# Up-sampling products of a banded filter in groups of 32 rows instead of 64, over four banks

### What is the reference?

```python
x = x + sin(einsum('oc,chw->ohw', W, coord) + b[:, None, None])      # x: (2, 512, 256, 256)
out = x + bias[None, :, None, None]
out = _sep_upfirdn(out, up_filter * 2, up=2, down=1, pad=UP_PAD)     # (2, 512, 512, 512)
out = leaky_relu(out, 0.2) * sqrt(2)
out = _sep_upfirdn(out, down_filter, up=1, down=2, pad=DOWN_PAD)     # (2, 512, 256, 256)
```

### Which lines change?

A group is now 32 rows of the image, so there are 8 groups per image in place of 4. A product takes 32 rows, 128 columns of weights and up to 74 columns of the band. Four products, one in each quarter of TensorE's rows, go to four different banks, and four rounds bring every group to every bank. The up rows stage takes both images of the pair at once (two banks of each), the up columns stage all four banks of `y_ps`. The banks are released by the last round alone, and a stage waits for all four banks ahead of its first round. The finished images (`o_bank`) go to `a_ps` instead of `p_ps`, and the semaphore of ScalarE's copies of the up rows is split in two.

```diff
--- before.py
+++ after.py
@@ -24,9 +24,12 @@
-    GROUPS = H // HALF
+    QUARTER = P // 4
+    QUARTERS = P // QUARTER
     UPW = 138
-    UP_SPAN = [(max(0, P * g - 5), min(UP, P * g + 133), max(0, P * g - 5) + 5 - P * g) for g in range(GROUPS)]
+    UP_SPAN = [(max(0, HALF * g - 5), min(UP, HALF * g + 69), max(0, HALF * g - 5) + 5 - HALF * (g - g % 2))
+               for g in range(H // QUARTER)]
     DNW = 72
     DN_SPAN = [(max(0, HALF * k - 3), min(H, HALF * k + 67), max(0, HALF * k - 3) + 4 - HALF * k) for k in range(UT)]
@@ -152,7 +155,7 @@
         x_summed = [sem(f"x_summed{i}") for i in range(2)]
         a_half = [sem(f"a_half{i}") for i in range(2)]
         a_made = sem("a_made")
-        a_copied = sem("a_copied")
+        a_copied = [sem(f"a_copied{i}") for i in range(2)]
         y_half = [sem(f"y_half{i}") for i in range(2)]
         y_made = sem("y_made")
         y_first_moved = sem("y_first_moved")
@@ -189,7 +192,7 @@
         def o_bank(m):
-            bank = p_ps[:, m % 2, :] if m < IMAGES - 2 else y_ps[:, 2, :]
+            bank = a_ps[:, m % 2, :] if m < IMAGES - 2 else y_ps[:, 2, :]
             return bank.rearrange("p (t h) -> p t h", t=2)
         def a_banks(m):
@@ -370,7 +373,7 @@
                 act.wait_ge(a_made, m + 1)
                 reached(act, y_made, 2 * (m - 3))
-                nc.scalar.copy(a_sb[m % 4][:, :, :], a_banks(m)[:, :, :]).then_inc(a_copied, 1)
+                nc.scalar.copy(a_sb[m % 4][:, :, :], a_banks(m)[:, :, :]).then_inc(a_copied[m % 2], 1)
             def move_y(m, i, moved):
@@ -587,20 +590,28 @@
-            def up_product(bank, data, g, cols, first):
-                lo, hi, start = UP_SPAN[g]
-                rows = slice(g % 2 * HALF, g % 2 * HALF + HALF)
-                return nc.tensor.matmul(bank[:, lo:hi], data[rows, g // 2, cols], up_band[rows, start:start + hi - lo],
-                                        start=first, stop=True, skip_group_check=True)
-            def up_round(even, odd, data, even_cols, odd_cols, first, used=()):
-                for g in range(GROUPS):
-                    bank, cols = (even, even_cols) if g % 2 == 0 else (odd, odd_cols)
-                    last = up_product(bank, data, g, cols, first and g < 2)
-                    if g < len(used):
-                        last.then_inc(used[g][0], -used[g][1])
+            def up_product(bank, data, q, t, cols, first):
+                lo, hi, start = UP_SPAN[QUARTERS * t + q]
+                rows = slice(q * QUARTER, q * QUARTER + QUARTER)
+                return nc.tensor.matmul(bank[:, lo:hi], data[rows, t, cols], up_band[rows, start:start + hi - lo],
+                                        start=first, stop=True, skip_group_check=True, tile_position=(q * QUARTER, 0))
+            def up_round(parts, r, used=(), made=None):
+                order = [(b - r) % QUARTERS for b in range(QUARTERS)]
+                at = 0
+                for t in range(HT):
+                    for b, q in enumerate(order):
+                        bank, data, cols = parts[b]
+                        last = up_product(bank, data, q, t, cols, r == 0 and t == 0)
+                        if at < len(used):
+                            last.then_inc(used[at][0], -used[at][1])
+                        at += 1
+                        if made and t == HT - 1 and b % 2:
+                            last.then_inc(made, 1)
                 return last
             def cols_of(i):
@@ -609,48 +620,43 @@
-            def up_rows_first(m, used=()):
-                pe.wait_ge(x_summed[m % 2], 1)
-                banks = a_banks(m)
-                up_round(banks[:, 0, :], banks[:, 1, :], x_sum[m % SUMS], cols_of(0), cols_of(1), True,
-                         ((x_summed[m % 2], 1), *used)).then_inc(a_half[m % 2], 1)
-            def up_rows_second(m, used=()):
-                pe.wait_ge(a_half[m % 2], 1)
-                banks = a_banks(m)
-                up_round(banks[:, 1, :], banks[:, 0, :], x_sum[m % SUMS], cols_of(1), cols_of(0), False,
-                         ((a_half[m % 2], 1), *used)).then_inc(a_made, 1)
             def up_rows_pair(m, p_there=True, y_there=True):
-                up_rows_first(m)
+                parts = [(a_banks(m + n)[:, i, :], x_sum[(m + n) % SUMS], cols_of(i)) for n in range(2) for i in range(2)]
+                used = []
+                for n in range(2):
+                    pe.wait_ge(x_summed[n], 1)
+                    used.append((x_summed[n], 1))
                 if p_there:
                     pe.wait_ge(p_copied, 2)
-                up_rows_first(m + 1, ((p_copied, 2),) if p_there else ())
-                up_rows_second(m)
+                    used.append((p_copied, 2))
+                up_round(parts, 0, used).then_inc(a_half[0], 1)
+                pe.wait_ge(a_half[0], 1)
+                up_round(parts, 1, [(a_half[0], 1)]).then_inc(a_half[1], 1)
+                pe.wait_ge(a_half[1], 1)
+                up_round(parts, 2, [(a_half[1], 1)]).then_inc(a_half[0], 1)
+                pe.wait_ge(a_half[0], 1)
+                used = [(a_half[0], 1)]
                 if y_there:
                     pe.wait_ge(y_first_moved, 1)
-                up_rows_second(m + 1, ((y_first_moved, 1),) if y_there else ())
-            def up_cols(m, first_free, second_free, used=()):
-                data = a_sb[m % 4]
-                for pair, free in enumerate((first_free, second_free)):
-                    i, j = 2 * pair, 2 * pair + 1
-                    if free:
-                        pe.wait_ge(*free)
-                        used = (free, *used)
-                    up_round(y_ps[:, i, :], y_ps[:, j, :], data, cols_of(i), cols_of(j), True,
-                             used).then_inc(y_half[pair], 1)
-                    used = ()
-                for pair in range(2):
-                    i, j = 2 * pair, 2 * pair + 1
-                    pe.wait_ge(y_half[pair], 1)
-                    up_round(y_ps[:, j, :], y_ps[:, i, :], data, cols_of(j), cols_of(i), False,
-                             ((y_half[pair], 1),)).then_inc(y_made, 1)
+                    used.append((y_first_moved, 1))
+                up_round(parts, 3, used, a_made)
+            def up_cols(m, free):
+                parts = [(y_ps[:, i, :], a_sb[m % 4], cols_of(i)) for i in range(UT)]
+                for s, count in free:
+                    pe.wait_ge(s, count)
+                up_round(parts, 0, free).then_inc(y_half[0], 1)
+                pe.wait_ge(y_half[0], 1)
+                up_round(parts, 1, [(y_half[0], 1)]).then_inc(y_half[1], 1)
+                pe.wait_ge(y_half[1], 1)
+                up_round(parts, 2, [(y_half[1], 1)]).then_inc(y_half[0], 1)
+                pe.wait_ge(y_half[0], 1)
+                up_round(parts, 3, [(y_half[0], 1)], y_made)
             def down_product(bank, tiles, data, used=()):
@@ -679,28 +685,29 @@
             def down_rows_odd(m, o_there=True, used=()):
                 pe.wait_ge(z_made[1], 1)
-                used = ((z_made[1], 1), *used)
-                for half in range(2):
-                    if o_there:
-                        pe.wait_ge(o_copied[half], 1)
-                        used += ((o_copied[half], 1),)
-                    down_product(p_bank(m, half), (2 * half, 2 * half + 1), z[m % 2], used).then_inc(p_made, 1)
-                    used = ()
+                pe.wait_ge(a_copied[1], 1)
+                down_product(p_bank(m, 0), (0, 1), z[m % 2], ((z_made[1], 1), (a_copied[1], 1))).then_inc(p_made, 1)
+                if o_there:
+                    for n in range(2):
+                        pe.wait_ge(o_copied[n], 1)
+                        used += ((o_copied[n], 1),)
+                down_product(p_bank(m, 1), (2, 3), z[m % 2], used).then_inc(p_made, 1)
             def down_cols(m, used=()):
                 down_product(o_bank(m), range(HT), p_rows[m % 2], used).then_inc(o_made, 1)
             def up_pair(m):
-                up_cols(m, (p_copied, 2), None)
+                up_cols(m, [(p_copied, 2)])
                 up_rows_pair(m + 2)
-                up_cols(m + 1, None, (y_second_moved, 1))
+                up_cols(m + 1, [(y_second_moved, 1)])
             def down_pair(m):
-                pe.wait_ge(a_copied, 2)
-                down_cols(m - 2, ((a_copied, 2),))
+                pe.wait_ge(a_copied[0], 1)
+                down_cols(m - 2, ((a_copied[0], 1),))
                 down_cols(m - 1)
                 down_rows_even(m)
                 down_rows_odd(m + 1)
@@ -716,16 +723,14 @@
             pe.wait_ge(up_band_ready, 1)
             up_rows_pair(0, False, False)
-            pe.wait_ge(a_copied, 1)
-            up_cols(0, None, None, ((a_copied, 1),))
-            pe.wait_ge(a_copied, 1)
-            up_cols(1, (y_first_moved, 1), (y_second_moved, 1), ((a_copied, 1),))
+            up_cols(0, [(a_copied[0], 1)])
+            up_cols(1, [(a_copied[1], 1), (y_first_moved, 1), (y_second_moved, 1)])
```

(4 more changed lines are left out.)

### What does the profiler show before the change?

How to read it: one execution, slowest core, us unless ns; L and a number is a source line. 1 busy time by engine, 2 the same in 40 slices (tenths; PEclk the granted TensorE clock), 3 DMA queues, 4 the chain that set the end, 5 groups by cost and what they waited for, 6 DMA issues and landing times.

```text
span 776.9 us, 42633 instructions; the slowest of 8 cores (770.1 to 776.9 us)
## 1 busy us (share of the span) xinstructions
PE 759.9 (98%) x18462; PEld 743.6 (96%) x18462; DVE 502.1 (65%) x673; ACT 529.2 (68%) x713; POOL 170.4 (22%) x151
## 2 busy tenths in 40 slices
PE   6969999999999999999999999999999999999998
PEld 5869999999999999999999999999999999999998
DVE  7726756756756756756756766756766766766764
ACT  3636766766766766766776776776776776776774
POOL 6212122122122122122122122122122122122120
PEclk9989999999999999999999999999999999999999
DMA  3624533443443443543543443443443443544312
GB/s 77 123 67 99 131 110 99 129 116 94 128 118 92 128 127 82 129 121 88 129 134 82 123 130 81 128 133 79 127 134 81 124 135 77 126 135 78 98 54 84
DMA packets 85698, 84.13 MB, mean 108 GB/s; under 512 B 3925, under 2 KB 85654, under 8 KB 85654
## 3 DMA queue, kind: packets, MB, share of 16 engines
q1 hardware_dynamic: 85424, 83.56, 40.9%
q10 hardware_dynamic: 230, 0.14, 0.1%
HBM read 49.92 MB, written 33.76 MB: 108 GB/s over the span
## 4 chain that ended last, share of the span: by engine, by line
PE 95%; issue 2%; DMA 1%; DVE 1%; ACT 0%; SPq 0%; DVEq 0%; ACTq 0%
PE p_ps L662 32%; PE y_ps L593 32%; PE y_ps L662 16%; PE a_ps L593 8%; PE p_ps L593 8%; DMA up_band_raw<-up_band_dram 0%; DMA up_band_dram<-zeros 0%; DMA up_band_dram<-in_up_filter_dram 0%; DVE x_sum L489 0%; PE a_ps L777 0%; DVE z L526 0%; DVE z L521 0%; PE p_ps L757 0%; SPq L230 0%; ACT a_sb L373 0%
## 5 line engine op out<-in xcount | busy, mean ns | idle before, releaser
L526 DVE SCALAR_TENSOR_TENSOR z<-z 128x1024 f32<-128x1024 f32 x319 | 311.5, 1012 | 45.4 <-PE p_ps L593 36.8
L341 POOL TENSOR_TENSOR x_sum<-x_raw,f_sb 128x512 f32<-128x512 f32 x124 | 154.8, 1270 | 574.7 <-DVE f_sb L512 574.7
L593 PE MATMUL y_ps<-up_band,a_sb 64*128 64x133 f32 (+1 forms) x4096 | 267.0, 280 | 5.3 <-issue 3.0
L593 PEld LDWEIGHTS y_ps<-up_band,a_sb 64*128 64x128 f32 x4096 | 248.6, 188 | 10.4 <-issue 5.9
L379 ACT ACTIVATE z<-y_ps 128x1024 f32<-128x1024 f32 x192 | 189.7, 1023 | 71.3 <-PE y_ps L593 71.3
L521 DVE TENSOR_SCALAR z<-y_ps 128x1024 f32<-128x1024 f32 x64 | 78.4, 1224 | 207.8 <-PE y_ps L593 207.8
L662 PE MATMUL y_ps<-down_band,z 128*64 128x67 f32 x4032 | 132.5, 224 | 3.1 <-issue 3.1
L662 PE MATMUL p_ps<-down_band,p_rows 128*64 128x67 f32 x4032 | 134.1, 225 | 0.2 <-ACT a_sb L373 0.2
L662 PEld LDWEIGHTS p_ps<-down_band,p_rows 128*64 128x64 f32 x4032 | 125.3, 137 | 8.2 <-issue 0.4
L662 PE MATMUL p_ps<-down_band,z 128*64 128x67 f32 x4032 | 130.9, 223 | 0.0
L662 PEld LDWEIGHTS y_ps<-down_band,z 128*64 128x64 f32 x4032 | 127.0, 138 | 3.4 <-issue 3.4
(11 more groups left out here) (68 smaller groups left out, 116.6 us busy)
## 6 DMA issues: line engine op xcount, KB each, us to landing
x_raw<-in_x_dram SPq DMA_DIRECT2D x63, 512.0 KB, 4.2
out_dram<-o_out SPq DMA_DIRECT2D x63, 512.0 KB, 6.0
f_rows<-trig_dram SPq DMA_DIRECT2D x62, 256.0 KB, 5.5
x_raw<-in_x_dram SPq DMA_DIRECT2D x2, 256.0 KB, 3.0
out_dram<-o_out SPq DMA_DIRECT2D x1, 256.0 KB, 2.2
trig_dram<-trig SPq DMA_DIRECT2D x1, 128.0 KB, 2.8
out_dram<-o_out ACTq DMA_DIRECT2D x1, 128.0 KB, 1.8
out_dram<-o_out SPq DMA_DIRECT2D x1, 128.0 KB, 2.0
```

What stands on the lines that cost most here:

```text
L341: nc.gpsimd.tensor_tensor(x_sum[m % SUMS][:, :, :], x_raw[c % X_BUFFERS][:, n, :, :], f_sb[c % 2][:, :, :], ALU.add).then_inc(x_summed[n], 1)
L526: return nc.vector.scalar_tensor_tensor(banks, banks, SLOPE, banks, ALU.mult, ALU.max)
L593: return nc.tensor.matmul(bank[:, lo:hi], data[rows, g // 2, cols], up_band[rows, start:start + hi - lo], start=first, stop=True, skip_gro ...
```

### How fast was the old version?

| | |
|---|---|
| time, median of 3 runs | 777.21 us (777.17 to 778.55) |
| profiled execution | 778.5 us, span 776.9 us |
| cores | 770.1 to 776.9 us, granted clock 0.993 to 0.998 |
| PE (matmul) busy | 759.9 us, 98%, 18462 instructions |
| PEld (weight load) busy | 743.6 us, 96%, 18462 instructions |
| ScalarE busy | 529.2 us, 68% |
| VectorE busy | 502.1 us, 65% |
| GpSimd busy | 170.4 us, 22% |
| chain of waits, shares of the span | PE 95%; by line, up products (L593) 48%, down products (L662) 48% |

### Did it help?

New time over old: 1.7145, so slower.

The kernel after takes 1334.5 us (median, 1332.5 to 1336.0) beside 777.9 us for the kernel before: ratio 1.7145, 95% interval 1.7098 to 1.7191. The change made it slower by 557 us.

What follows compares the result with a forecast made beforehand. It took TensorE as the bound (PE busy 98%). Per pair, -0.1 us from shorter steps and +0.3 us from later handovers made +0.2 us, times 64 pairs +13 us: 790 us, range 765 to 850, chance of slower 0.72.

Steps and rivals of the forecast that it cites:

- a late handover of banks: Up stages: halves released nearly together at the end, ScalarE's copies about 0.35 us later; counted as +0.3 us per pair.
- eight steps of 0.22 us: Up stages: still eight steps per image, each set by two loads, 2 x 0.11 = 0.22 us in place of 0.23.
- a gain of 0.1 us per pair: Up stages: shorter steps, 0.24 us per pair at best, half spent on issue, counted as -0.1 us.
- The step of four products: Up stages: 0.22 us in place of 0.23, if four loads run side by side as two do.
- 0.24 us at best: Up stages: 24 steps per pair of images, each 0.01 us shorter, if issue adds nothing.
- the two dangers that the prediction named: Up stages: only two loads run at once, or issue binds; about 820 us with 0.25 us steps, over 1000 with doubled steps.
- The later release of the banks: Before the even image's down product: wait for VectorE's first leaky pass on the odd image, 0.2 to 0.3 us per pair.
- The only much slower cases considered: Up stages: two loads at once or issue binding; 0.25 us steps give about 820 us, steps twice as long over 1000.

### Why was the prediction wrong?

The prediction was 790 us (765 to 850), slower by 13 us. The kernel took 1334.5 us. It went the forecast way, but by luck: the one loss in the forecast's sum, a late handover of banks, doesn't show in the changed kernel's trace, and the two losses that made the time were not in the sum.

**Main cause, missed entirely: the waits between rounds.** A round is 8 products in the changed kernel, 4 in the one before; four rounds make a stage. In the kernel before, a stage's rounds alternated between two sets of banks, so its last two rounds each waited for one that lay two rounds back and was done. With four products side by side over four banks, every round writes all four banks, and so each of the last three rounds of a stage waits for the round just before it. TensorE must finish that round's last product and signal it before the first load of the next may start: the rounds start 0.85 us apart in the changed kernel's trace at full clock, in place of 0.46 us. These waits alone, added to the kernel before (64 rows, full columns), took it from 777.3 to 1024.3 us, so 247 us, or 0.43 us for each of nine waits in each of 64 pairs. The diff showed them as a wait behind each round. This is the step of the prediction that failed: it counted an up stage as eight steps of 0.22 us, one right behind the other, with a gain of 0.1 us per pair, and so put the waits between the rounds at nothing. It read the diff only for when other engines get their data. (Its eight steps "per image" are those of the up columns; with the up rows an image has twelve, and its sum rightly uses 24 per pair.)

**Second cause, missed too: the clock.** In the changed kernel the granted clock falls from 1.0 to 0.5 (2.4 to 1.2 GHz) in the up stages and comes back only in the later down stages; its mean is 0.69. That took 250 to 300 us: with the nine waits, products on 64 rows took 1024.3 us at clock 1.0 when they streamed 133 or 138 columns, and 1322.0 us at clock 0.68 when they streamed 69 or 74. It is not the 32 rows, nor the number of instructions: with 32 rows, four side by side, and all the waits, the kernel took 1071.9 us at clock 0.99 with long products and 1321.3 us at 0.70 with short ones (both with each quarter of the rows held to one bank; exchanged as in the changed kernel, 1334.5 us). Nor is it the short products alone: without the waits between rounds, short products on 32 rows ran at 0.98 to 0.99 and took 825.9 us. Waits and short products together bring the clock down. The 247 us for the waits and the 298 us between the two kernels on 64 rows make 545 us of the 557 us measured. On 32 rows the two kernels are only 249 us apart, as long products also make a round 0.06 us longer at full clock; an estimate from these rows takes off 35 us for the nine waits in 64 pairs and puts the waits at 260 us, the clock at 284 us. Either way 12 to 13 us are left, which were not followed up. The Trainium skill, in TensorE: Matmul & The Clock Gate, section "A second HAM failure mode: psum-queue depth-cycling", tells of a kernel whose frequent short idle stretches between groups of matmuls let the clock swing between its two levels. The changed kernel's trace agrees, with its short products (idle stretches of 0.16 to 0.3 us, clock between 1.0 and 0.5 in every pair), and that of the kernel before with the same waits does not: with idle stretches of 0.15 to 0.26 us between its rounds the clock stayed at 1.0.

**The step of four products: right.** The prediction put it at 0.22 us in place of 0.23, set by the loads, which still take 128 columns however few rows they have, and so a gain of almost nothing. Without the waits between rounds, with each quarter held to one bank, the four loads did run side by side, at 0.22 to 0.225 us a step, and the two up stages that no other wait lengthened took 0.06 and 0.07 us less than before, so about 0.19 us per pair for three; the prediction had 0.24 us at best and counted 0.1. Halving the columns on 64 rows also left 8 load records at 0.55 us. The Trainium skill, in TensorE: Matmul & The Clock Gate, section "LDWEIGHTS (loading the stationary operand)", says that a load's time goes by its columns and not by its rows; these steps agree. Neither of the two dangers that the prediction named (only two loads at once, or issue as the limit) came true.

**The later release of the banks: right in kind, but not in this kernel.** The prediction expected a wait of 0.2 to 0.3 us per pair before the even image's down rows. In the changed kernel it isn't there: ahead of those loads TensorE stood idle for 0.1 us in the whole span, with 20.8 us for a pair in place of 11.6 and the same work for the other engines. In the kernel without the waits between rounds it is there, 0.3 us (that stage starts 2.21 us after the one before it, in place of 1.91). A second wait of the same sort was missed: the first round of the up rows stage now takes both images, and starts 0.42 us later behind GpSimd's second sum (2.26 us after the even image's up columns in place of 1.84). With the shorter steps taken off, a pair takes 12.24 us in place of 11.61, 40 us in all, and the kernel 825.9 us. That this lies inside the range of 765 to 850 us doesn't bear out the sum, which had 13 us; and that kernel is not the change without its waits, as its banks are never exchanged.

**What was left out of the range.** The only much slower cases considered were two loads at a time instead of four and slow issue. Both put the loss into the length of a step, while it lay in the waits between the rounds and in the clock.

### What carries over to other kernels?

When a change lets one round of products fill all banks in use, look at what the next round waits for: a wait of TensorE on its own last product cost 0.43 us here, nearly as much as the 0.46 us of a whole round. The kernel before avoided it by keeping a second set of banks to work on in between. Shortening products whose step is set by their loads gained next to nothing here, and with gaps between the rounds the clock then fell to half; so read the granted clock beside the busy share, which still was 91% at a mean clock of 0.69.

### What did the runs show of the hardware?

- More work ran faster. With the waits in place, doubling the streamed columns of every up product took the kernel from 1321.3 to 1071.9 us, as the granted clock went from 0.70 to 0.99.
- Four weight loads in the four quarters of TensorE's rows ran side by side as well as two in its halves: without waits between the rounds 0.113 us from one group of loads of 128 columns to the next, against 0.115 us.
- A third of the waits (3 of 9 per pair) with short products was enough to bring the clock down in every third or fourth pair: mean clock 0.88 to 0.90, and 151 us in place of the 77 us that three waits of 0.4 us make over 64 pairs.
- The busy share of PE hid most of it: in the changed kernel's up stages at full clock, waits and all, PE is busy mostly 72 to 83% of a microsecond, and in the down columns stage at half clock 100%, while that stage took 3.7 us in place of 1.9.
